# First attention of an 8-core Trainium2 program: turned maxima in two DMAs, softmax sums from 16 rows, and the first pass masked by VectorE inside its row maxima

**Profiler page.** How to read it: one execution, slowest core, us unless ns; L and a number is a source line. 1 busy time by engine, 2 the same in 40 slices (tenths; PEclk the granted TensorE clock), 3 DMA queues, 4 the chain that set the end, 5 groups by cost and what they waited for, 6 DMA issues and landing times.

```text
span 699.1 us, 9736 instructions; the slowest of 8 cores (687.7 to 699.1 us)
## 1 busy us (share of the span) xinstructions
PE 618.4 (88%) x3645; PEld 494.7 (71%) x3645; DVE 384.6 (55%) x715; ACT 280.4 (40%) x599; POOL 337.9 (48%) x256
## 2 busy tenths in 40 slices
PE   6799998989978789079999978979998999899986
PEld 6688886866645555068888767867887888788765
DVE  4244006266534510062333287898988889898754
ACT  4333324115533443043333243644553545445441
POOL 3498654011131131117766373486756667675511
PEclk9899999979978979589999999999999999999999
DMA  8542200563242211243321064123224222223000
GB/s 249 138 128 96 49 1 0 78 136 53 55 76 43 49 18 22 64 165 106 122 68 23 0 203 130 46 74 103 68 75 119 62 76 91 90 76 91 1 1 30
DMA packets 28990, 53.80 MB, mean 77 GB/s; under 512 B 8592, under 2 KB 9488, under 8 KB 28816
## 3 DMA queue, kind: packets, MB, share of 16 engines
q1 hardware_dynamic: 28944, 53.19, 28.4%
HBM read 44.65 MB, written 0.52 MB: 65 GB/s over the span
## 4 chain that ended last, share of the span: by engine, by line
PE 55%; DVE 14%; DMA 12%; SPq 8%; ACT 5%; issue 4%; POOL 1%; DVEq 0%; POOLq 0%; ACTq 0%
PE ps L585 16%; PE ps L600 9%; DMA a_r<-n_xn 5%; PE ps L1712 5%; PE ps L1642 4%; PE ps L1629 3%; PE ps L1737 3%; PE ps L1673 3%; DMA hb<-in_deq_b 3%; SPq L1420 2%; DVE r_p L1786 2%; SPq L1409 2%; ACT r_p L1878 2%; PE ps L882 2%; DMA n_xn<-a_rs 2%
## 5 line engine op out<-in xcount | busy, mean ns | idle before, releaser
L710 DVE SCALAR_TENSOR_TENSOR f_h<-ps,f_bias,f_silu 128x512 f32<-128x512 f32 (+1 forms) x24 | 16.8, 705 | 123.3 <-ACT f_silu L685 123.3
L1170 DVE TENSOR_REDUCE a_nmax<-ps 128x1 f32<-128x512 f32 (+3 forms) x128 | 54.1, 481 | 41.5 <-PE ps L1073 41.0
L585 PE MATMUL ps<-xh,f_hi 128*128 128x512 f32 (+1 forms) x192 | 73.2, 381 | 4.1 <-DVE xl L401 4.1
L734 POOL TENSOR_TENSOR f_lo<-f_raw,f_hi 128x1024 fp32r<-128x1024 f32 x22 | 53.6, 2439 | 46.1 <-ACT f_hi L649 45.6
L585 PE MATMUL ps<-xh,f_lo 128*128 128x512 f32 (+1 forms) x192 | 72.8, 379 | 0.0
L585 PE MATMUL ps<-xl,f_hi 128*128 128x512 f32 (+1 forms) x192 | 72.7, 379 | 0.0
L1245 ACT ACTIVATE a_p<-ps 128x512 f32<-128x512 f32 (+1 forms) x96 | 43.9, 521 | 47.9 <-PE ps L1101 47.8
L1608 POOL TENSOR_TENSOR r_al<-r_raw,r_ah 128x512 fp32r<-128x512 f32 x40 | 53.6, 1358 | 15.3 <-ACT r_ah L1599 11.9
L1968 POOL TENSOR_TENSOR r_t<-r_t,r_sw 128x512 f32<-128x512 f32 x22 | 28.5, 1297 | 63.2 <-DVE r_sw L1821 63.2
L1099 PE MATMUL ps<-a_q,a_k 128*128 128x512 f32 (+3 forms) x128 | 43.4, 426 | 15.4 <-DMA a_q<-a_mm 15.1
L761 POOL TENSOR_TENSOR f_hl<-f_h,f_hh 128x512 fp32r<-128x512 f32 (+1 forms) x24 | 30.2, 1260 | 50.4 <-ACT f_hh L690 50.2
(11 more groups left out here) (185 smaller groups left out, 1847.3 us busy)
## 6 DMA issues: line engine op xcount, KB each, us to landing
r_raw<-in_at_w SPq DMA_DIRECT2D x80, 256.0 KB, 2.7
f_raw<-in_ffn_w SPq DMA_DIRECT2D x18, 769.0 KB, 4.7
a_raw<-in_at_w SPq DMA_DIRECT2D x10, 256.0 KB, 5.9
a_q<-a_qh SPq DMA_DIRECT2D x16, 128.0 KB, 4.9
x<-in_x SPq DMA_DIRECT2D x4, 256.0 KB, 5.1
a_k<-a_kh SPq DMA_DIRECT2D x16, 64.0 KB, 2.7
a_q<-a_ql SPq DMA_DIRECT2D x8, 128.0 KB, 5.3
a_oc<-a_o SPq DMA_DIRECT2D x8, 128.0 KB
```

The costliest lines, as they stand in the source:

```text
L585: last = self.nc.tensor.matmul(pr.ps[:, bank, tok], w[buf][:, cols], x[:, c, tok], start=(c == 0 and a == 0), stop=(c == C - 1 and a == 2))
L734: self.nc.gpsimd.tensor_tensor(pr.f_lo[buf][:, self.GATE_UP], pr.f_raw[buf][:, self.GATE_UP], pr.f_hi[buf][:, self.GATE_UP].bitcast(F32), ...
L1170: self.nc.vector.tensor_reduce(pr.a_nmax[:, g % 2, at:at + 1], pr.ps[:, bank, col:col + P * (q + 1)], AX.X, ALU.max, negate=True).then_inc ...
```

**Old kernel.**

- time, median of 3 runs: 701.83 us (698.55 to 705.91)
- profiled execution: time, span of its slowest core: 700.89 us, 699.1 us
- spans of the 8 cores: 687.7 to 699.1 us
- busy, share of the span: TensorE, VectorE, ScalarE, GpSimd: 88%, 55%, 40%, 48%
- granted TensorE clock of the profiled core: 0.941

**Computes.**

```python
B, S, D = (2, 256, 512)          # here the input is (4, 512, 512)
NH, NKV = (32, 8)
HD = D // NH                     # 16
SCALE = HD ** (-0.5)
q = (x @ wq).reshape(b, s, NH, HD)
k = (x @ wk).reshape(b, s, NKV, HD)
v = (x @ wv).reshape(b, s, NKV, HD)
scores = jnp.einsum('bihd,bjhd->bhij', q, k) * SCALE
scores = jnp.where(causal, scores, jnp.finfo(scores.dtype).min)
attn = jax.nn.softmax(scores, axis=-1)
out = jnp.einsum('bhij,bjhd->bihd', attn, v)
return out.reshape(b, s, NH * HD) @ wo
```

**Modification.**

- First pass: the mask matmul goes; one matmul writes the score block. VectorE's reduction becomes a `tensor_tensor_reduce`, which adds a mask table (zeros, then the causal tile, bf16 in SBUF), writes the sum back to PSUM and gives the row maximum. Maxima are no longer negated there; the two parts of the turned maxima are.
- The turned maxima of a group lie in 16 rows at 0 or 32 and go out in two DMAs instead of four, ahead of the sums in the DMA queue's program; the transpose is issued before the next head's scores.
- The sums are taken from 16 rows (`1::8`) into a 128 x 64 tile, and inverses go to 16 rows, each broadcast to 4 rows instead of 4 rows to 16 each. Taking the sums no longer waits for the scaling of the group before.
- The last group's sums are not sent: VectorE inverts the whole copied output in two halves of the columns, and one DMA a half spreads them. Results of unit 1 move to either side of the last group's `values`, and the last scaling is done in halves.

```diff
-    AHEAD_RESULTS = {33: ((0, 0), (0, 1)), 34: ((0, 2), (0, 3)), 36: ((1, 0), (1, 1)), 37: ((1, 2), (1, 3))}
+    AHEAD_RESULTS = {33: ((0, 0), (0, 1)), 34: ((0, 2), (0, 3))}
...
-            own = col + P * q
-            nc.tensor.matmul(pr.ps[:, bank, col:own + P], q2[:, P * q:P * q + P], k2[:, 0:P * (q + 1)],
-                             start=True, stop=False)
-            nc.tensor.matmul(pr.ps[:, bank, own:own + P], pr.identb[:], pr.maskb[:, 0:P], start=False,
-                             stop=True).then_inc(self.score, 1)
+            nc.tensor.matmul(pr.ps[:, bank, col:col + P * (q + 1)], q2[:, P * q:P * q + P], k2[:, 0:P * (q + 1)],
+                             start=True, stop=True).then_inc(self.score, 1)
...
+            if n and n % self.GROUP == 0 and n <= H0:
+                self.turn_maxima(pe, n // self.GROUP - 1)
             if n < H0:
                 self.scores(pe, n)
-            if n and n % self.GROUP == 0 and n <= H0:
-                self.turn_maxima(pe, n // self.GROUP - 1)
...
+        for t in pr.halves(TB)[0]:
+            self.result(pe, 1, t)
         self.values(pe, self.GROUPS_IN_ALL - 1)
+        for t in pr.halves(TB)[1]:
+            self.result(pe, 1, t)
...
-            at = 2 * TB * (i % 2) + TB * (i // 2) + q
-            self.nc.vector.tensor_reduce(pr.a_nmax[:, g % 2, at:at + 1], pr.ps[:, bank, col:col + P * (q + 1)], AX.X,
-                                         ALU.max, negate=True).then_inc(self.max, 1)
+            at = self.turned_rows(g).start + 2 * TB * (i % 2) + TB * (i // 2) + q
+            scored = pr.ps[:, bank, col:col + P * (q + 1)]
+            self.nc.vector.tensor_tensor_reduce(scored, scored, pr.a_causal[:, P * (TB - 1 - q):], 1.0, -3e38, ALU.add,
+                                                ALU.max, pr.a_nmax[:, g % 2, at:at + 1]).then_inc(self.max, 1)
...
-        dve.wait_ge(self.relay, 64 * g + 32)
-        sums = pr.a_rs[0:64, g % 2, :]
-        self.nc.vector.reciprocal(sums, sums).then_inc(self.inv, 1)
+        dve.wait_ge(self.relay, 32 * (g + 1))
+        self.nc.vector.reciprocal(pr.a_rs[:], pr.a_rs[:]).then_inc(self.inv, 1)
+
+    def invert_last(self, dve, cols, n):
+
+        pr, g = self.pr, self.GROUPS_IN_ALL - 1
+        dve.wait_ge(self.copied, g + n + 1)
+        self.nc.vector.reciprocal(pr.n_xn[:, 1, cols], pr.a_o[:, g % 2, cols]).then_inc(self.inv, 1)
...
-            for half in range(2):
-                row = P // 2 * half + 3 * HD0 + part
-                sp.dma_start(pr.a_q2[u][row:row + 1, at:at + 2, :].bitcast(F32),
-                             pr.a_mm[8 * half:8 * half + 8, g % 2, part, :].bitcast(F32)).then_inc(self.m_in, 16)
+            row = 3 * HD0 + part
+            sp.dma_start(pr.a_q2[u][row::P // 2, at:at + 2, :].bitcast(F32),
+                         pr.a_mm[self.turned_rows(g), part, :].bitcast(F32)).then_inc(self.m_in, 16)
...
         sp.wait_ge(self.copied, g + 1)
-        after(sp, self.scaled, g)
-        sp.dma_start(pr.a_rs[0:64, g % 2, :], pr.a_o[1::32, g % 2, :]).then_inc(self.relay, 16)
+        sp.dma_start(pr.a_rs[:], pr.a_o[1::8, g % 2, :]).then_inc(self.relay, 16)
         after(sp, self.o_lo, g - 1)
         sp.dma_start(pr.a_oc[rows, :], pr.a_o[0::2, g % 2, :]).then_inc(self.relay, 16)
...
-        lines = pr.n_xn[0:self.GROUP, 0, :]
+        lines = pr.n_xn[0:16, 0, :]
         sp.wait_ge(self.inv, g + 1)
-        after(sp, self.relay, 64 * g)
-        sp.dma_start(lines, pr.a_rs[0:64, g % 2, :]).then_inc(self.relay, 16)
-        sp.wait_ge(self.relay, 64 * g + 48)
-        after(sp, self.scaled, g - 1)
-        sp.dma_start(pr.a_r[rows, :], lines.unsqueeze(1).broadcast_to([self.GROUP, HD0, SEQ])).then_inc(self.relay, 16)
+        after(sp, self.scaled, g)
+        sp.dma_start(lines, pr.a_rs[:]).then_inc(self.back, 16)
+        sp.wait_ge(self.back, 32 * g + 16)
+        sp.dma_start(pr.a_r[rows, :], lines.unsqueeze(1).broadcast_to([16, 4, SEQ])).then_inc(self.back, 16)
+
+    def send_last(self, sp):
+
+        pr, g = self.pr, self.GROUPS_IN_ALL - 1
+        rows = slice(64 * (g % 2), 64 * (g % 2) + 64)
+        after(sp, self.o_lo, g - 1)
+        sp.wait_ge(self.copied, g + 2)
+        sp.dma_start(pr.a_oc[rows, :], pr.a_o[0::2, g % 2, :]).then_inc(self.relay, 16)
+        sp.wait_ge(self.scaled, g)
+        for n, tiles in enumerate(pr.halves(NT)):
+            cols = token_columns(tiles)
+            sp.wait_ge(self.inv, g + n + 1)
+            sp.dma_start(pr.a_r[rows, cols], pr.n_xn[1::2, 1, cols]).then_inc(self.back_last[n], 16)
...
             if n % self.GROUP == 0:
+                if n <= H0:
+                    self.spread_maxima(sp, n // self.GROUP - 1)
                 if n >= 3 * self.GROUP:
                     self.send_out(sp, n // self.GROUP - 3)
-                if n <= H0:
-                    self.spread_maxima(sp, n // self.GROUP - 1)
```

More of the change, by code:

```diff
@@ L189, in place @@
             self.a_nmax = tensor(f, "a_nmax", [P, 2, P])
-            self.a_mm = tensor(f, "a_mm", [P, 2, 2, P], F32R)
-            self.a_rs = tensor(f, "a_rs", [P, 2, 32])
+            self.a_mm = tensor(f, "a_mm", [P, 2, P], F32R)
+            self.a_rs = tensor(f, "a_rs", [P, 64])
+            self.a_causal = tensor(f, "a_causal", [P, SEQ], BF16)
         self.d_wh = tensor(keep, "d_wh", [P, C, D], F32R)
@@ L950, in __init__ @@
         self.relay = sem(f"{tag}_relay")
+        self.back = sem(f"{tag}_back")
         self.inv = sem(f"{tag}_inv")
@@ L954, in __init__ @@
         self.o_lo = sem(f"{tag}_o_lo")
+        self.back_last = (self.back, self.m_in)
+        self.back_last_total = (32 * self.GROUPS_IN_ALL - 16, 32 * self.GROUPS_IN_ALL + 16)
         self.x_new = self.taken
@@ L1028, in result @@
         pr = self.pr
-        pe.wait_ge(self.o_lo, 2 * u + 2)
+        pe.wait_ge(self.o_lo, 2 * u + 2 + (u == UNITS0 - 1 and t >= TB // 2))
         pe.wait_ge(self.w_lo, PIECES0.index(("o", u)) + 1)
@@ L1090, in shifted_scores @@
         if m % self.GROUP == 0:
-            pe.wait_ge(self.m_in, 64 * (g + 1))
+            pe.wait_ge(self.m_in, 32 * (g + 1))
         if m == 0:
@@ L1155, in tensor, with turned_rows @@
                 self.result(pe, u, t)
+    @staticmethod
+    def turned_rows(g):
+        return slice(32 * (g % 2), 32 * (g % 2) + 16)
     def maxima(self, dve, n):
@@ L1178, in maxima_lo @@
         dve.wait_ge(self.m_hi, g + 1)
-        self.nc.vector.tensor_tensor(pr.a_mm[0:16, g % 2, 1, :], pr.ps[0:16, self.W, 0:P],
-                                     pr.a_mm[0:16, g % 2, 0, :].bitcast(F32), ALU.subtract).then_inc(self.m_lo, 1)
+        rows = self.turned_rows(g)
+        self.nc.vector.scalar_tensor_tensor(out=pr.a_mm[rows, 1, :], in0=pr.ps[rows, self.W, 0:P], scalar=-1.0,
+                                            in1=pr.a_mm[rows, 0, :].bitcast(F32), op0=ALU.mult,
+                                            op1=ALU.subtract).then_inc(self.m_lo, 1)
     def mask_table(self, dve):
@@ L1186, in mask_table, with causal_table @@
         self.nc.vector.tensor_copy(self.turned_mask(), pr.ps[:, self.T0BANK, 0:P]).then_inc(self.taken, 1)
+    def causal_table(self, dve):
+        pr = self.pr
+        dve.wait_ge(pr.halved, 3)
+        self.nc.vector.memset(pr.a_causal[:, 0:SEQ - P], 0.0).then_inc(self.zeroed, 1)
+        self.nc.vector.tensor_copy(pr.a_causal[:, SEQ - P:], pr.maskf[:, 0:P]).then_inc(self.zeroed, 1)
     def invert(self, dve, g):
         pr = self.pr
-        dve.wait_ge(self.relay, 64 * g + 32)
-        sums = pr.a_rs[0:64, g % 2, :]
-        self.nc.vector.reciprocal(sums, sums).then_inc(self.inv, 1)
+        dve.wait_ge(self.relay, 32 * (g + 1))
[4 more added lines that the diff above has]
+        self.nc.vector.reciprocal(pr.n_xn[:, 1, cols], pr.a_o[:, g % 2, cols]).then_inc(self.inv, 1)
     def take(self, dve, item):
@@ L1212, in vector @@
         self.mask_table(dve)
+        dve.wait_ge(self.zeroed, self.ALL_ZEROED)
         for n in range(self.LAST_STEP + 2):
@@ L1223, in vector @@
         last = self.GROUPS_IN_ALL - 1
-        self.invert(dve, last)
+        for n, tiles in enumerate(pr.halves(NT)):
+            self.invert_last(dve, token_columns(tiles), n)
         dve.wait_ge(self.o_lo, last)
[L1226 to L1229, removed]
+        for n, tiles in enumerate(pr.halves(NT)):
+            cols = token_columns(tiles)
+            dve.wait_ge(self.relay, 32 * last + 16)
+            dve.wait_ge(self.back_last[n], self.back_last_total[n])
+            self.scale(nc.vector, last, cols)
+            dve.wait_ge(self.o_hi, last + n + 1)
+            self.scaled_lo(nc.vector, last, cols)
         def residual(t):
@@ L1250, in maxima_hi @@
         act.wait_ge(self.turn, g + 2)
-        after(act, self.m_in, 64 * (g - 1))
-        self.nc.scalar.copy(pr.a_mm[0:16, g % 2, 0, :], pr.ps[0:16, self.W, 0:P]).then_inc(self.m_hi, 1)
+        after(act, self.m_in, 32 * (g - 1))
+        rows = self.turned_rows(g)
```

(55 more changed lines are left out.)

**Estimate beforehand.** TensorE was taken to bound the 16-wide attention until about 274 us, then the relay of the softmax sums. Savings of 17 + 8 + 11 = 36 us, taken as 30 us, made 672 us, range 658 to 692.

**After the run.** New time over old: 0.9553, so faster.

The kernel after takes 673.15 us (median of 4 runs, 670.26 to 711.45) against 702.17 us before; the ratio is 0.9553, 95% interval 0.9489 to 0.9617, which is 31 us of the time before. In two of the four runs, and in runs of the last two experiments, some cores were held at a lower clock: the ratios leave such runs out, so what a part is worth is taken from them, and the times of the last two experiments stand in brackets and their traces are read instead.

What follows compares the result with a forecast made beforehand.

Steps and rivals of the forecast that it cites:

- 128 mask matmuls at 0.13 us each, 17 us: First pass of the 16-wide attention: removing these matmuls from TensorE saves 17 us, at the chain's full-clock price.
- VectorE's 13 us, mostly on idle time: Masked maximum: accumulator read-out may add about 0.1 us each, 13 us over 128, mostly on a half-idle engine.
- The 6 us taken off the sum for a lower clock and for VectorE: Whole sum: 36 us taken as 30 us, for a lower TensorE clock and VectorE's longer maxima.
- Two DMAs for four, 8 us: Turned maxima: two DMAs ahead of the sums and an earlier transpose take about half of TensorE's 15.1 us idle, 8 us.
- The end, 11 us: Last scaled output: TensorE's 19.5 us wait shrinks through 16-row broadcasts and a last group skipping two relays, returning about 11 us.
- The strongest way to end slower: Score steps: masked maximum takes 1.36 us, VectorE's 54 us become 108 and pace them, ending near 710 us; slower 0.05.

Runs made afterwards that it cites:

- the last two experiments: The kernel after with the first pass's mask left out, (679.86 us); and the kernel after with the inversion waiting for its sums alone, (677.98 us).

**Why the time was right and its largest term was not.**

The change made the kernel 29 us faster (31 us by the ratio), and the main cause is the new path of the softmax sums (through 16 rows instead of 4, without the wait for the group before, and with the last group inverted where it lies): with the mask on VectorE and the maxima in two DMAs but the sums sent as before, the kernel takes 696.56 us and its ratio is 0.9925 where the whole change has 0.9553, so that part is worth 26 us of the 31. Each taken off the whole change, the parts add up to more than 31 us, as one helps the other. The forecast was 672 us and the time is 673.15 us, but the forecast's sum put its largest share, 17 us, on the part that is worth next to nothing. The total came out by luck, because that error and the one on the sums have opposite signs.

- **128 mask matmuls at 0.13 us each, 17 us: wrong, and the step that failed.** It took the time that the chain of waits charges to an operation for time that comes free when the operation goes. With the mask put back on TensorE, and all else as after, the kernel takes 674.5 us and the ratio is 0.9564 against 0.9553, so the mask's move is worth 1 us, well inside the interval; with the mask moved to VectorE the score steps are even 3.3 us longer (124.4 us against 121.1). Done alone, on the kernel before, the move brings about 3 us, and hardly any in the score steps (137.2 us against 137.5). TensorE did not carry the score steps, as the forecast had it, but was one station of a loop. Before, a part of what it saved went into the wait for the maxima's rows (15.1 us, and about 19 us with the mask's move alone). After, VectorE's maxima release the DMA queue, the DMA's landing releases VectorE's inversion of the sums, and the next maxima release TensorE. TensorE's freed time there becomes idle time, and the granted clock follows: between 190 and 245 us it is 0.81 to 0.86 on all 8 cores, and 0.91 to 1.00 with the mask on TensorE, so that the remaining matmuls run longer.
- **The price of these matmuls was misread as well.** The forecast calls 0.13 us the price at full clock, but that row lies in a stretch at the lower of the clock's two levels (granted clock 0.50 from 199.1 to 200.8 us). At full clock (1.00 from 223.8 to 224.7 us) the same chain charges 0.07 us, which makes 9 us for 128, and with the mask's move alone TensorE's work fell by 9.5 us. The row at full clock, in the kernel before:

```profile
223.88 0.07 PE ps L1073
```

- **That this loop is what holds the score steps was tried.** Letting the inversion wait for its sums alone, and not for the output copy behind them, shortened the score steps from 124.4 to 113.0 us, with the clock back at 0.94 to 0.97 in that stretch. With no mask on either engine they take 120.0 us, so VectorE's longer maxima hold 4.4 us, and the rest of the missing gain is the loop and the clock. How much of it is the idle time and how much the clock was not taken apart.
- **VectorE's 13 us, mostly on idle time: over-sized, and not all on idle time.** The add itself was as expected (700 ns for 512 columns); each accumulator read shows as 139 ns where 0.1 us was allowed, but the next maximum overlaps with about half of it. One head's four maxima take 1.90 us from first to last where four plain ones take 1.69, which is 7 us over 32 heads, and VectorE's work rose by 6.1 us with the mask's move alone (384.6 to 390.7 us). TensorE now waits 9.9 us for maxima, a wait that was not there.
- **The 6 us taken off the sum for a lower clock and for VectorE: right in kind, too small for what they had to cover.** Both came, and with the loop's waits they left next to nothing of the mask's move.
- **Two DMAs for four, 8 us: right within the noise.** With four DMAs behind the sums put back, the ratio is 0.9685, so the kernel takes 9 us more (5.0 us of it in the score steps of the median core), and TensorE's wait for the rows is 14.5 us again; after, it is 0.2 us. This part pays in full only with the sums' new path: ahead of it, it shortens the score steps from 137.2 to 128.4 us and the time by 3.2 us only (699.76 to 696.56 us), as the end grows from 21.0 to 26.4 us.
- **The end, 11 us: right in kind, under-sized.** TensorE's wait for the last output fell from 19.5 to 4.1 us, and the way from the last values to the last projection from 22.4 to 8.4 us, 14 us in all. The broadcast from 16 rows took 3.39 us (2.6 was forecast, 6.85 before), the reciprocal of a half 1.72 us (1.7), the last group's chain 8.4 us (6 to 8). What the forecast missed is that the old chain, one group every 13.8 us, would have taken back half of the time won ahead of it: with it the end is 26.4 us long, not 21.8. No run takes this path apart, so what the 16 rows, the dropped wait for the group before, the last group's own way and the moved results are worth each stays open.
- **The strongest way to end slower**, a masked maximum at twice the price, did not come: 700 ns, not 1,360.

The Trainium skill, "DMA: Bandwidth & Descriptors", section "Rules for kernel authors", says that an outermost dimension of fewer than 16 confines a DMA to at most that many engines. The broadcasts agree in direction: 6.85 us with 4 rows outermost, 3.39 us with 16, a half and not a quarter. In the middle of the broadcast from 4 rows (276.5 to 281.5 us) the 16 DMA engines are busy 0.23 of the time, close to 4 of 16.

The Trainium skill, "TensorE: Matmul & The Clock Gate", section "What's actually happening", says that the clock has two levels, 1.2 and 2.4 GHz, and falls to the lower when TensorE idles. The traces agree: the 32 value matmuls of a group take 2.29 us at a granted clock of 1.00, in the kernel with the mask on TensorE, and up to 4.29 us at 0.53 on the slowest core of the kernel after (240.43 to 244.72 us), where TensorE has been waiting for maxima.

**What to carry to other kernels.**

A duration on the chain of waits is not yet a gain: look up at which clock it was taken, follow the chain until it returns to the same instruction, and ask what the engine will wait for once the operation is gone. If the loop goes through a DMA or another engine, shorten that leg first; here one wait on the wrong half of a pair of DMAs held the score steps by 11.4 us, and 128 matmuls by nothing that the runs could show. And price parts of a change in their order: a shorter middle pays in full only when what follows does not keep its own period.

**What the runs showed of the hardware.**

A masked maximum with write-back to PSUM is two instructions in the trace, 700 ns and 139 ns for 512 columns, but the second overlaps with the next one: one head's four maxima took 1.90 us from first to last on the chain, against 1.69 us for the plain ones. The reciprocal costs by the column: 0.35 us for 64 rows of 32 columns, 0.55 us for 128 rows of 64, 1.72 us for 128 rows of 256, about 6 ns more for each further column. Taking bf16 matmuls of 0.07 to 0.13 us away from TensorE lowered the clock that the others were granted in the stretch where TensorE waited: of two kernels that differ in the 128 mask matmuls alone, the one with them had 0.94 to 1.00 on cores 2 to 5 between 190 and 245 us, the one without 0.87 to 0.88, and the score steps took 121.1 us (all 8 cores) and 120.0 us (cores 2 to 5). It does not follow everywhere: in the kernel before, the same stretch had 0.72 to 0.89 with these matmuls, and 0.79 to 0.84 with the mask's move alone.
